# Closing stage of attention: inverted denominators, bf16 bias rows, normalisation on ScalarE, tokens kept in SBUF

**Profile.** The page is one execution under the profiler, slowest core; times in us unless marked ns, Lnnn a source line. Parts: engine busy times, 40 slices in busy tenths (PEclk is TensorE's granted clock), DMA queues, the critical chain, the costliest instruction groups (busy, mean ns, idle before and its releaser), DMA issues. The chain is left out here.

```text
span 3156.3 us, 55007 instructions
## 1 busy us (share of the span) xinstructions
PE 2916.4 (92%) x20896; PEld 2048.5 (65%) x20896; DVE 2261.1 (72%) x3172; ACT 1442.3 (46%) x2420; POOL 766.8 (24%) x833
## 2 busy tenths in 40 slices
PE   8969999999999997799699999999999995999998
PEld 4633333333333332455588888888888885999998
DVE  8977777777777772488688878888878882555554
ACT  4533777777777776000123322323322322655564
POOL 4530212121121212354222222222222220010111
PEclk9976999999999999566799999999999998999999
DMA  6784545545454541565643333443333444665653
GB/s 213 265 223 63 96 83 87 91 79 101 77 94 85 86 75 39 178 194 159 177 101 90 93 88 88 103 108 93 90 88 88 107 104 160 213 208 200 208 209 107
DMA packets 364922, 395.41 MB, mean 125 GB/s; under 512 B 19537, under 2 KB 316882, under 8 KB 354258
## 3 DMA queue, kind: packets, MB, share of 16 engines
q1 hardware_dynamic: 364754, 393.15, 48.8%
HBM read 224.01 MB, written 168.30 MB: 124 GB/s over the span
## 5 line engine op out<-in xcount | busy, mean ns | idle before, releaser
L635 DVE TENSOR_REDUCE att_mx<-att_row_ps 128x1 f32<-128x1024 f32 (+7 forms) x768 | 710.5, 955 | 244.4 <-PE att_row_ps L701 232.4
L597 ACT ACTIVATE att_probs<-att_col_ps 128x512 f32<-128x512 f32 (+3 forms) x1536 | 674.0, 493 | 319.3 <-PE att_col_ps L723 307.0
L1229 PE MATMUL disp_ring<-moe_phi,moe_xfT 128*128 (+1 forms) x4096 | 485.3, 277 | 31.5 <-ACT disp_kept L1192 26.9
L1229 PEld LDWEIGHTS disp_ring<-moe_phi,moe_xfT 128*128 128x128 f32 x4096 | 478.5, 193 | 50.9 <-ACT disp_kept L1192 34.9
L698 PE MATMUL att_row_ps<-att_k,att_q 96*128 96x512 bf16 (+3 forms) x1536 | 454.6, 340 | 54.7 <-DMA att_k<-parts 25.4
L1216 POOL TENSOR_TENSOR disp_probs<-disp_probs,disp_inverse 128x1024 f32<-128x1024 f32 x128 | 301.1, 2352 | 794.7 <-DVE disp_inverse L1145 794.7
L1197 ACT ACTIVATE disp_probs<-disp_probs 128x1024 f32<-128x1024 f32 x128 | 135.3, 1057 | 739.2 <-DVE disp_probs L1129 739.2
L1243 PE MATMUL disp_slots_ps<-disp_xf,disp_probs 128*128 128x256 f32 x2048 | 465.1, 380 | 5.6 <-POOL disp_probs L1216 5.6
L723 PE MATMUL att_col_ps<-att_q,att_k 99*128 99x512 bf16 (+3 forms) x1536 | 450.6, 332 | 18.4 <-ACT att_probs L597 18.3
L1243 PEld LDWEIGHTS disp_slots_ps<-disp_xf,disp_probs 128*128 128x128 f32 x2048 | 380.6, 191 | 53.4 <-POOL disp_probs L1216 6.6
L723 PEld LDWEIGHTS att_col_ps<-att_q,att_k 99*128 99x128 bf16 x1536 | 141.8, 97 | 332.5 <-issue 223.4
(11 more groups left out here) (114 smaller groups left out, 3862.5 us busy)
## 6 DMA issues: line engine op xcount, KB each, us to landing
logits<-disp_kept SPq DMA_DIRECT2D x128, 512.0 KB, 5.0
comb_rows<-logits SPq DMA_DIRECT2D x64, 1024.0 KB, 5.1
parts<-qkv_parts SPq DMA_DIRECT2D x64, 384.0 KB, 2.8
att_q<-parts SPq DMA_DIRECT2D x192, 128.0 KB, 5.3
att_k<-parts SPq DMA_DIRECT2D x192, 128.0 KB, 7.8
v_ones<-qkv_v_ones SPq DMA_DIRECT2D x16, 1024.0 KB, 5.5
att_v<-v_ones SPq DMA_DIRECT2D x32, 512.0 KB, 10.5
att_T<-att_o_sb SPq DMA_DIRECT2D x32, 512.0 KB, 3.2
```

The source lines that it names most:

```text
L597: ins = act.activation(probs[i][:, h, 0:width], col_ps[slot][:, 0:width], ACT.Exp, scale=float(HD) ** -0.5)
L635: ins = dve.tensor_reduce(dst, src, AX.X, ALU.max)
L1229: ins = pe.matmul(ring[slot][:, b, :], xfT[:, e, b * S + t * P:b * S + (t + 1) * P], phi_sb[:, e, bass.ds(c * P, P)], start=(e == 0), stop ...
```

**Starting point.**

| | before |
|---|---|
| time of the profiled execution | 3158.05 us |
| its span | 3156.3 us |
| PE / DVE / ACT / POOL busy, of the span | 92% / 72% / 46% / 24% |
| granted TensorE clock, 1275 to 1350 us | 0.50 |
| the same, 1350 to 1400, 1400 to 1450, 1450 to 1500 us | 0.67, 0.64, 0.60 |
| DMA, 1300 to 1500 us | 144 to 199 GB/s |
| last store of attention issued | 1251.63 us |
| first matmul of dispatch | 1521.63 us |

**Reference program.**

```python
def attention(Q):                       # (8, 1024, 256)
    q, k, v = heads(Q @ W_packed + b_packed)
    probs = softmax(where(causal, q @ k.T / sqrt(16), -inf))
    return join(probs @ v) @ W_out + b_out

def experts(x):
    logits = einsum('bmd,dnp->bmnp', x, phi)
    dispatch = softmax(logits, axis=0)              # over the batches
    combine = softmax(logits.reshape(b, m, n * p))  # over the slots
    slots = einsum('bmd,bmnp->bnpd', x, dispatch)
    y = einsum('bnpd,nde->bnpe', slots, W) + b
    return einsum('bnpd,bmnp->bmd', y, combine)

x = x + layernorm(attention(layernorm(x)))
x = x + layernorm(experts(layernorm(x)))
```

**Change tried.** In attention, the denominators of a batch are loaded (as 128 rows of 128) during the next batch, inverted on VectorE and stored; the last batch's follow at the end. The closing stage loses its opening block. Its bias is split into three bf16 parts, two copies side by side, so that one bf16 matmul with three rows of ones covers 512 columns; there are two of them a unit in place of four fp32 ones. Both normalisations become ScalarE activations with scale and bias, for which GpSimd works out minus mean times the root; the addition of x moves from GpSimd to VectorE. The normalised tokens `xf` are written into a tile that dispatch reads directly, so their store and their load go. Buffers fall from four to three, the load of phi moves behind the first loads, and the loops are unrolled.

```diff
-        step.done(dve.tensor_scalar(self.mean[:, :], self.mean2[:, :], 0.5, None, ALU.mult))
+        step.done(dve.tensor_scalar(self.mean[:, :], self.mean2[:, :], 0.5 * self.sign, None, ALU.mult))
...
+                def load_den(b):
+                    sp.wait_ge(o_stored, ONE + 16 * NQUAD * (b + 1))
+                    sp.dma_start(den[:, :], out_T[b].rearrange("(h r) (c n) -> h r c n", r=2 * HD, n=P)[:, HD, :, :]).then_inc(den_ready, 16)
+                def store_inverse(b):
+                    sp.wait_ge(inverse_made, ONE + b + 1)
+                    sp.dma_start(inverse_out[b].rearrange("h (c n) -> (h c) n", n=P), inverse[:, :]).then_inc(inverse_stored, 16)
                 def body(b, g, two, three):
                     q = b * NQUAD + g
+                    if b > 0 and g == 1:
+                        load_den(b - 1)
+                    if b > 0 and g == 3:
+                        store_inverse(b - 1)
...
+                load_den(B - 1)
+                store_inverse(B - 1)
+                sp.wait_ge(inverse_stored, ONE + 16 * B)
...
+                def invert(b):
+                    dve.wait_ge(den_ready, ONE + 16 * (b + 1))
+                    if b > 0:
+                        dve.wait_ge(inverse_stored, ONE + 16 * b)
+                    dve.reciprocal(inverse[:, :], den[:, :]).then_inc(inverse_made, 1)
...
+                    if b > 0 and g == 2:
+                        invert(b - 1)
...
+    BIAS = 3
+    xfT, xf, phi_sb = res
     with Place(nc, "close") as place:
         sb, ps, sem, sems = place.sb, place.ps, place.sem, place.sems
-        NBUF = 4
+        NBUF = 3
         w = sb("w", [P, ET, E])
         bo = sb("bo", [1, E])
-        ones = sb("ones", [1, P])
+        bo_rest = sb("bo_rest", [1, E])
+        bo_part = sb("bo_part", [1, BIAS, 2, E], BF16)
+        bias = sb("bias", [BIAS, 2, E], BF16)
+        ones = sb("ones", [BIAS, P], BF16)
...
-        xf = [sb(f"xf{j}", [P, NT, E]) for j in range(2)]
-        moments = [[Moments(place, f"m{i}{k}", NT) for k in range(2)] for i in range(2)]
+        moments = [[Moments(place, f"m{i}{k}", NT, -1) for k in range(2)] for i in range(2)]
         rstd = [[sb(f"rstd{i}{k}", [P, NT]) for k in range(2)] for i in range(2)]
+        start = [[sb(f"start{i}{k}", [P, NT]) for k in range(2)] for i in range(2)]
...
-                den_rows = att_T.rearrange("b (h r) n -> (b h) r n", r=2 * HD)[:, HD, :]
-                sp.dma_start(flat(num[0][:, :, :]), den_rows).then_inc(den_ready, 16)
...
+                def load_num(u):
+                    b, n = rows_of(u)
+                    k = u % NBUF
+                    rows = att_T[b, :, n].rearrange("o (t h r) n -> (o t) h r n", t=ET, r=2 * HD)
+                    inverses = inverse_in[b, :, n].rearrange("o (t h) n -> (o t) h n", t=ET)
+                    if u >= NBUF:
+                        sp.wait_ge(h_ready, ONE + u - NBUF + 1)
+                    for t in range(ET):
+                        sp.dma_start(num[k][:, t, :], rows[t, :, 0:HD, :]).then_inc(num_ready[k], 16)
+                        sp.dma_start(inv[k][:, t, :], inverses[t].unsqueeze(1).to_broadcast([TB, HD, HALF])).then_inc(num_ready[k], 16)
+                def load_x(u):
+                    k = u % NBUF
+                    if u >= NBUF:
+                        sp.wait_ge(x1_ready, ONE + u - NBUF + 1)
+                    sp.dma_start(xs[k][:, :, :], tokens(x, u)).then_inc(x_ready[k], 16)
+                def store(u):
+                    sp.wait_ge(x1_ready, ONE + u + 1)
+                    sp.dma_start(tokens(x1_out, u), x1[u % NBUF][:, :, :]).then_inc(x1_stored[u % NBUF], 16)
...
+                load_num(0)
+                sp.dma_start(bo[:, :], b_out.unsqueeze(0)).then_inc(bo_ready, 16)
                 sp.dma_start(w[:, :, :], w_out.rearrange("(t p) n -> p t n", p=P)).then_inc(w_ready, 16)
...
+                load_x(0)
+                load_num(1)
+                sp.wait_ge(bo_step, ONE + 4)
+                sp.dma_start(bias[:, :, :], bo_part[:, :, :, :]).then_inc(bias_ready, 16)
+                load_x(1)
+                load_num(2)
+                load_x(2)
+                sp.dma_start(phi_sb[:, :, :], phi.rearrange("(t p) x s -> p t (x s)", p=P)).then_inc(phi_ready, 16)
+                for u in range(1, UNITS):
+                    if u + 2 < UNITS:
+                        load_num(u + 2)
+                    store(u - 1)
+                    if u + 2 < UNITS:
+                        load_x(u + 2)
+                store(UNITS - 1)
...
-                        sp.dma_start(tokens_of(xf_out, rows), xf[(j - 1) % 2][:, :, :]).then_inc(xf_stored[(j - 1) % 2], 16)
...
+                def divide(u):
+                    k = u % NBUF
+                    pool.wait_ge(num_ready[k], ONE + 64 * (u // NBUF + 1))
                     pool.tensor_tensor(num[k][:, :, :], num[k][:, :, :], inv[k][:, :, :], ALU.mult).then_inc(att_ready, 1)
...
+                def root(i, u):
+                    k = u % 2
+                    pool.wait_ge(ve_ready[i], ONE + u + 1)
+                    if u >= 2:
+                        pool.wait_ge((hn_ready, xf_ready)[i], ONE + u - 1)
+                    pool.tensor_tensor(rstd[i][k][:, :], moments[i][k].ve[:, :], minus_half[:, :], ALU.pow).then_inc(rstd_ready[i], 1)
+                    pool.wait_ge(rstd_ready[i], ONE + u + 1)
+                    pool.tensor_tensor(start[i][k][:, :], moments[i][k].mean[:, :], rstd[i][k][:, :], ALU.mult).then_inc(start_ready[i], 1)
+                for u in range(2):
+                    divide(u)
+                for u in range(UNITS + 1):
+                    if u < UNITS:
+                        root(0, u)
+                    if u >= 1:
+                        root(1, u - 1)
+                    if u + 2 < UNITS:
+                        divide(u + 2)
...
             @block.vector
             def _(dve):
...
+                dve.wait_ge(bo_ready, ONE + 16)
+                twice = lambda row: row[:, :].unsqueeze(1).to_broadcast([1, 2, E])
+                dve.tensor_copy(bo_part[:, 0, :, :], twice(bo)).then_inc(bo_step, 1)
+                dve.wait_ge(bo_step, ONE + 1)
+                dve.tensor_tensor(bo_rest[:, :], bo[:, :], bo_part[:, 0, 0, :], ALU.subtract).then_inc(bo_step, 1)
+                dve.wait_ge(bo_step, ONE + 2)
+                dve.tensor_copy(bo_part[:, 1, :, :], twice(bo_rest)).then_inc(bo_step, 1)
+                dve.wait_ge(bo_step, ONE + 3)
+                dve.tensor_tensor(bo_part[:, 2, :, :], twice(bo_rest), bo_part[:, 1, :, :], ALU.subtract).then_inc(bo_step, 1)
+                def stats(i, u, step):
+                    k = u % 2
+                    if i == 0:
+                        dve.wait_ge(h_ready, ONE + u + 1)
+                        rows = [h_ps[k][:, t, :] for t in range(NT)]
+                    else:
+                        dve.wait_ge(x1_ready, ONE + u + 1)
+                        rows = [x1[u % NBUF][:, t, :] for t in range(NT)]
+                    if u >= 2:
+                        dve.wait_ge(start_ready[i], ONE + u - 1)
+                    moments[i][k].of(dve, step, rows, E).then_inc(ve_ready[i], 1)
+                for u in range(UNITS + 1):
+                    now, before = u < UNITS, u >= 1
+                    step = Steps(dve, dve_step, max(0, 2 * u - 1) * STEPS, (now + before) * STEPS)
                     if now:
-
-                        dve.wait_ge(h_ready, ONE + u + 1)
-                        moments[0][k].of(dve, step, [h_ps[k][:, t, :] for t in range(NT)], E).then_inc(ve_ready[0], 1)
+                        stats(0, u, step)
                     if before:
...
+                        k = (u - 1) % NBUF
+                        dve.wait_ge(hn_ready, ONE + u)
+                        dve.wait_ge(x_ready[k], ONE + 16 * ((u - 1) // NBUF + 1))
+                        dve.tensor_tensor(x1[k][:, :, :], x1[k][:, :, :], xs[k][:, :, :], ALU.add).then_inc(x1_ready, 1)
+                        stats(1, u - 1, step)
                     step.end()
...
-                rounds(dve, body, UNITS, NBUF, extra=1)
             @block.scalar
             def _(act):
-                with act.Fori(0, UNITS) as u:
+                def copy_T(u):
                     act.wait_ge(turned_ready, ONE + u + 1)
                     for t in range(ET):
-                        ins = act.activation(xfT[:, t, bass.ds(u * HALF, HALF)], turned[t][:, :], ACT.Copy)
+                        ins = act.activation(xfT[:, t, u * HALF:(u + 1) * HALF], turned[t][:, :], ACT.Copy)
                     ins.then_inc(xfT_ready, 1)
+                for u in range(UNITS + 2):
+                    if u >= 2:
+                        copy_T(u - 2)
+                    if u < UNITS:
+                        k = u % NBUF
+                        act.wait_ge(start_ready[0], ONE + u + 1)
+                        if u >= NBUF:
+                            act.wait_ge(x1_stored[k], ONE + 16 * (u // NBUF))
```

(130 more changed lines are left out.)

17 lines of the change are left out of this document (6 added, 11 removed).

**Predicted.** It took TensorE, largely at half clock, to bound the stage between attention and dispatch, with VectorE next. Unit 45, opening 6, tail 3 and dispatch 10, less attention's 3, gave 61 us saved: 3097 us, range 3080 to 3118.

**After the run.** The edit saved 2.9% of the run time.

The kernel after the change takes 3064.58 us, the median of four runs (3060.22 to 3074.72), against 3158.26 us before (3155.05 to 3159.64): a ratio of 0.9708, 95% interval 0.9687 to 0.9728.

What follows compares the result with a forecast made beforehand.

Steps and rivals of the forecast that it cites:

- A unit of 10.6 us, a gain of 45 us: Closing stage, between attention and dispatch: a unit takes 10.6 us, 3.0 us less, 45 us over fifteen steps.
- 0.9 us of bf16 bias: TensorE in closing: two bf16 bias matmuls of 512 columns take an estimated 0.9 us at half clock, from attention's 0.34 us.
- ScalarE, put at 4 us a unit: Closing stage: ScalarE, which takes over the x-hat row from VectorE, has about 4 us of work a unit.
- VectorE held by GpSimd: Closing stage: VectorE's x-hat pass waits behind GpSimd's tensor operations, 5.4 us for four tiles against 1.4 us with GpSimd idle.
- DMA of 9 us a unit: Closing stage: DMA moves 2 MB a unit in place of 2.5, about 9 us at the rates seen.
- The opening, 6 us: Before closing's first matmul: smaller reciprocal and round trip, phi no longer ahead of first loads, 6 us off the 32.5.
- The tail, 3 us: End of closing: the tail after unit 15 loses 3 us.
- Dispatch, 10 us: Dispatch: the 8 MB load of xf goes, behind which logits' stores made ScalarE and TensorE wait; about 10 us come back.
- Attention, 3 us lost: Attention: eight added reciprocals, most of them hidden, cost 3 us.
- The strongest way to the slow side: Three-buffer loads or longer engine hand-over hold a unit at 14 us, attention's added waits stay visible: about 3166 us; slower 0.02.

**Why the prediction was wrong on the size and right on the direction.**

The prediction said 3097 us, range 3080 to 3118; measured are 3064.58 us. Its sum was 61 us; the traces differ by 96.5 us.

**The main cause of the measured gain** is the unit of 512 tokens in the closing stage, which went from 13.63 to 8.33 us, 79.5 us over fifteen steps. Two limits had to go for it, TensorE at half clock and VectorE waiting for GpSimd:

- The bias rows. With the four one-row fp32 bias matmuls put back alone, the kernel took 3100.69 us in place of 3064.58 us. TensorE was busy 20.00 of 20 us at a granted clock of 0.50, which is 1.2 GHz, and a unit took 13.5 us until the clock rose to 1.00 (2.4 GHz); from then on a unit took 8.73 us. With the same matmuls spread over 128 rows of the array it took 3067.62 us. With the bf16 bias alone in the kernel before, it took 3121.18 us against 3156.55 us.
- The engines' shares. With both normalisations back on VectorE and the addition on GpSimd, the kernel took 3111.52 us and a unit 11.86 us, VectorE busy 19.6 of 20 us. In one such unit 5.42 us were the x-hat pass (the second normalisation, four tiles from SBUF to SBUF), which takes 1.38 us when GpSimd is idle. With the addition taken from GpSimd and given to VectorE, it took 3089.41 us.

So the bias put back costs 36 us and the shares put back cost 47 us, of the 94 us.

The two limits also met in the clock. In the kernel before, TensorE reached the full clock four times in the stage, and projected one unit at it each time. Then it paused for 3.5 us, waiting for the x-hat pass, and went on at half clock; three times it was 30.5 us from there to the next rise, and the fourth time the stage ended first. The first time, four projection matmuls take 1.13 us before the pause, and behind it, from 1365.85 us, 2.08 us again:

```profile
1350.51 1.91 PE L1001 MATMUL close_turned<-all_ident,close_xf 128*128 128x128 f32 x8
...
1353.07 1.13 PE L985 MATMUL close_h_ps<-close_w,close_num 128*128 128x256 f32 x4
...
1362.81 1.97 PE L1001 MATMUL close_turned<-all_ident,close_xf 128*128 128x128 f32 x8 [3.55 <-DVE close_xf L959]
```

In the kernel after, TensorE also falls back behind pauses of about 3 us, though not behind each, but only for a few microseconds. Here eight projection matmuls take 3.40 us; the next eight, from 1358.46 us, take 1.99 us again:

```profile
1353.26 1.09 PE L1034 MATMUL close_turned<-all_ident,moe_xf 128*128 128x128 f32 x8 [3.15 <-ACT moe_xf L1005]
...
1354.60 3.40 PE L1023 MATMUL close_h_ps<-close_w,close_num 128*128 128x256 f32 x8
```

With the fp32 bias put back alone, no pause was longer than 1.03 us once the clock was full, and it stayed full to the end of the projections. So the form of the bias goes with how long TensorE stays at half clock, and the pauses behind VectorE with how often it falls back. The first is shown by the runs that changed the bias alone; the second is read from where the falls stand, as no run changed a pause alone.

Point by point:

**A unit of 10.6 us, a gain of 45 us: this step failed, by 34.5 us.** It took 4.4 us of fp32 bias away, put 0.9 us of bf16 bias in its place and left TensorE at the half clock that most of the stage had before, so that its 10 us of work would still be the limit. The number of matmuls was counted right, and the clock was kept as if it were given. It was not: it went to 0.83 to 0.97, and the 256 projection matmuls, untouched, fell from 117.7 to 74.9 us. With 13.7 us of bias and 19.4 us of transposes TensorE's rows are 108.0 us, 6.8 us a unit. Had the clock stayed at half, a unit can be estimated from the one of 13.5 us with the fp32 bias: less its four bias matmuls of 1.15 us, plus two bf16 ones of 0.6 us (their time at half clock in the kernel after), 10.1 us, near the forecast. In the kernel with the fp32 bias at full clock a unit is only 0.4 us longer than in the kernel after (8.73 against 8.33 us), so most of that bias's price was the clock.

Two of the step's numbers do not follow from its rows, and neither decides. Two matmuls of 0.34 us are 0.68 us, or 1.4 us if that figure is doubled for half clock, and not 0.9 us; measured are 13.7 / 16 = 0.86 us a unit at the higher clock. And ScalarE, put at 4 us a unit, takes 5.1 us, still less than a unit.

The Trainium skill, TensorE: Matmul & The Clock Gate, What's actually happening, says that activity monitoring holds the clock at half by default and releases it when TensorE has been busy. The rise itself agrees with this case, but by that rule a TensorE busy 20.00 of 20 us should not stay at 0.50, and with the one-row bias matmuls it did so from the stage's start through three units. The measurement decides: busy time alone doesn't tell the clock.

**VectorE held by GpSimd: right.** The prediction read the x-hat pass of 5.4 us as 1.4 us of work and the rest as waiting behind GpSimd. With VectorE normalising in the changed kernel, the pass took 5.42, 2.78 and 1.38 us beside two, one and no large GpSimd operations. Taking the addition from GpSimd shortened a unit from 11.86 to 10.48 us, although VectorE got 1.2 us more to do and was busy 19.4 of 20 us. The Trainium skill, SBUF — State Buffer, Who interferes with whom, says that VectorE in a two-port mode and GpSimd take turns at a shared pair of ports, and that the second to come is blocked rather than slowed. The trace agrees: the pass of 5.42 us ends 0.5 us after the second of two GpSimd operations that took 2.44 and 2.38 us back to back. In which mode VectorE ran it, no run here shows.

**DMA of 9 us a unit: too long.** It was no term of the sum. Its 2 MB in 9 us are 222 GB/s, more than the 144 to 199 GB/s that the stage had moved over stretches of 50 us, though it called them the rates seen. The kernel after moves 2.1 MB in 8.33 us, and with xf stored too a stretch reached 289 GB/s. The missing store is worth 13 us: with it put back the kernel took 3077.66 us.

**The opening, 6 us: 10.5 us measured.** The first matmul came 5.1 us sooner, near the forecast. Forgotten was that the first projections also become cheaper, 10.9 us from the first matmul to the first normalisation in place of 16.3 us. TensorE could have started sooner still: its first operand was ready at 1272.6 us, and it waited to 1278.07 us for the bias rows, which go over VectorE and a DMA.

**The tail, 3 us: 1.7 us measured.**

**Dispatch, 10 us: 3.8 us measured.** The prediction counted on the load of xf alone for the slow start. The copy of logits that waited 6.73 us for a store doesn't wait any more. But TensorE's next wait for a copy, 4.76 us, stands in both traces alike, also where the load is gone.

**Attention, 3 us lost: nothing seen.** The last store is issued at 1250.66 us in place of 1251.63 us with seven of the eight reciprocals of 0.95 us ahead of it; the eighth falls into the opening.

The terms add up: 34.5 + 4.5 - 1.3 - 6.2 + 4.0 = 35.5 us more than the 61 us forecast. Outside the unit the forecast was 16 us and 17.0 us came, which is luck: the misses of 4.5 and 4.0 us cancel those of 6.2 and 1.3 us. The strongest way to the slow side, a unit held at 14 us by the hand-over between engines or by three buffers, didn't come.

What stays open: what sets those 8.33 us. TensorE, VectorE and ScalarE all have idle time in them. Storing xf as well lengthens a unit by 0.96 us, and the fp32 bias at full clock by 0.4 us, so both traffic and TensorE's work still count. Whether the opening's 10.5 us come from the inverses or from the later load of phi wasn't tried. And the profiled run with the fp32 bias was the fastest of its four, 3087.02 us; that the others stayed at half clock for longer is read from their mean clocks (0.954 to 0.958 against 0.962), not from a trace.

**What to carry to other kernels.**

Read the granted clock of a stage beside TensorE's busy time. A stage that is busy all the time at 0.50 can hold more than its instructions are worth, and a cost taken from its rows is a cost at half clock; forecast it at both levels. A bias by a one-row fp32 matmul was not a small addition here: spread over 128 rows, or made as three bf16 rows over 512 columns, it let the stage run at 0.83 to 0.97. Before work is moved off a full VectorE, look at what GpSimd runs beside its SBUF-to-SBUF passes, as taking work from GpSimd can free more of VectorE than it gives it.

**What the runs showed of the hardware.**

- With the one-row fp32 bias put back, a TensorE that never paused from 1279 to 1333 us stayed at 0.50 over bias matmuls, projections and two runs of eight 128-row transposes. It rose behind the second of them, and then kept 1.00 with the same stream to 1430 us. So the same instructions run at either clock. With 128 rows in the bias matmuls it rose within 6 us of the first one.
- In the kernel before, TensorE went back to half clock behind each of four pauses of 3.48 to 3.55 us, and three times the next rise came 30.5 us after the pause, with TensorE busy on the one-row stream throughout.
- Small VectorE operations are held as well. In the kernel after, an operation on 4 elements a partition with both inputs in SBUF, which takes 0.17 us, took 1.81 us beside GpSimd's multiplication by the inverses:

```profile
1351.05 2.34 POOL L920 TENSOR_TENSOR close_num<-close_num,close_inv 128x1024 f32<-128x1024 f32 x1
...
1351.60 1.81 DVE L133 TENSOR_TENSOR close_m_mean<-close_m_stats 128x4 f32<-128x4 f32 x1
```
